# Neighbour sums from the upper halves in place, and row sums and counts spread through DRAM, in a graph attention and GRU kernel

## The chip, the cores and the metric

One core of one Trainium2 chip runs the whole kernel. The metric is the device time of one execution in microseconds (us), lower is better.

## The reference, cut to what matters

Two layers run over 8 graphs of 1024 nodes with 256 features. The first is masked attention with 8 heads of 32, an output projection, a residual and a normalisation (no scale yet). The second takes, for each node, the mean of its neighbours by edge label, a linear layer, a GRU cell and a normalisation.

```python
# layer 0, per graph
scores = einsum('bnhd,bmhd->bhnm', q, k) / sqrt(32), -inf where adj == 0
h = einsum('bhnm,bmhd->bnhd', softmax(scores), v) @ Wo + bo
x1 = layernorm(h + x) * gamma + beta
# layer 1, per graph
weight = (adj == label) / (sum(adj == label, -1) + 1e-8)      # labels 1..4; here adj is 0 or 1
agg = einsum('dbmn,bnh->bmdh', weight, x1)
out = relu(agg @ Wd.T + bd)
r = sigmoid(out @ Wri.T + bri + x1 @ Wrh.T + brh); z likewise
n = tanh(out @ Wni.T + bni + r * (x1 @ Wnh.T + bnh))
y = layernorm((1 - z) * n + z * x1) * gamma + beta
```

## The kernel before

All of it is written by hand: one program per engine, ordered by semaphores, with no scheduler. Each graph has two stages. **Stage A** (`phase_a`) is the attention. Its 32 steps are numbered q = 0 to 31: four quarters j (two groups of four heads by two halves of the nodes) times eight tiles t of 128 keys. In a step TensorE makes turned scores for two pairs of heads into the PSUM areas SP (L527), ScalarE takes their exponential into `probs` (L856, the name `ground` in rows), VectorE takes the minimum with the edge matrix (L1143), and TensorE multiplies by the values two steps later (L551). `probs` has three slots and SP two, so TensorE can be ahead of ScalarE by one step only. Between the steps TensorE has further work, written at fixed q: the four projections of queries and keys for the next graph as eight pieces at `PROJECT_AT` (L449; ScalarE and VectorE split each into an upper and a lower part one step later, L823 and L1063), the neighbour counts at q = 6 (L577), and what the change touches (below).

**Stage B** (`phase_b`) takes the output projection (`attended`), the residual and normalisation (`add_x`, `norm`), the neighbour sums (`neighbours`), and the GRU of this graph. In between stand the 64 score tiles of the next graph (`score_tiles`): TensorE L422, VectorE L1182 (adds the mask and takes the row maximum), ScalarE L885 (exponential with the row sum). These row sums, inverted, are `rowsum`, one column per head and tile of nodes.

Three things matter for the change.

- The attention output of a quarter, features on partitions, is multiplied by `recb` (L1096, `normalise`), in which each head's inverse row sums lie along the free axis and stand alike on 32 partitions. They get there by 16 matmuls per quarter (L568: a column of `rowsum` broadcast to 32 columns as weights, times the identity) into bank GB[3], and a copy by ScalarE (L866). Likewise `recip` for the neighbour sums (L1207): 4 matmuls per half (L496, `turn_counts`) and a copy (L837). `recb` is the upper half of `recip`.
- The neighbour sums are edge matrix (0 or 2^60, bf16) times x1, with x1 as three bf16 parts. Part one is a rounded copy `x1a` (first half by ScalarE L971, second by VectorE L1125), the rest is made by GpSimd (L1435), its rounded copy `x1b` by ScalarE (L902), and the last part `x1c` by GpSimd (L1441). In `neighbours` each part is the stationary operand (L613, names `turned` and `x1c`).
- All DMAs of the attention stage go through SyncE's one queue in the order of `sync_program`: x and xT, two tiles of the adjacency, and then the projected queries and keys, moved into the stacked layout by `move_part`, 12 or 24 transfers each time.

## Time and profile before

| what | value |
|---|---|
| median of 3 runs | 2082.17 us (2081.67 to 2082.32) |
| the profiled execution | 2079.33 us, span 2077.8 us |
| busy, share of the span | PE 88%, PEld 42%, VectorE (DVE) 80%, ScalarE (ACT) 68%, GpSimd (POOL) 12% |
| mean granted TensorE clock | 0.938 of 2.4 GHz |
| DMA traffic | 156.29 MB, mean 75 GB/s |

PE is TensorE's multiplying and PEld its loading of weights, which overlaps it. The modelled end of a matmul makes PE look fuller than it is; what TensorE costs is better read from the distance between the starts of its weight loads. In a row of the timeline the numbers are its start and length; "x8" is a run of eight instructions, and brackets at the end hold the engine's idle time before it and what ended it.

### The profile page before, as it was taken

The page shows a single profiled execution, that of the slowest core. Times are in us where ns is not written, and L with a number is a line of the kernel's source. Part 1 is how long each engine was busy: PE and PEld are TensorE (multiplying, and loading weights), DVE is VectorE, ACT ScalarE, POOL GpSimd, SP SyncE. Part 2 cuts the span into 40 slices and gives each one's busy share as a digit, 9 for nine tenths or more (in the row PEclk, how much of TensorE's full clock was granted, in tenths as well). Part 3 has the DMA queues.
Part 4 walks back from the last instruction along what each step waited for, and adds up shares of the span by engine and source line. Part 5 has one row for each costly group of instructions (what it writes and reads, how often), then busy time and mean ns, then how long its engine had stood idle before and what let it go on. Part 6 is the DMA issues. An engine that isn't in the chain of part 4 may idle for free. (4 is left out here: it accounts for less than half of the span.)

```text
span 2077.8 us, 24065 instructions
## 1 busy us (share of the span) xinstructions
PE 1825.3 (88%) x8509; PEld 882.3 (42%) x8509; DVE 1668.7 (80%) x2474; ACT 1404.1 (68%) x2061; POOL 240.7 (12%) x174
## 2 busy tenths in 40 slices
PE   5579999899888998889997998989988999988995
PEld 3234454344443354433543445433544435443442
DVE  3688888888878887888888888789888888889923
ACT  2587668775777757777588766876677775877621
POOL 0000020120210111120201202012011102012012
PEclk8558999999999999999999999999999999999997
DMA  6411342213312333113320233212321133201000
GB/s 177 124 64 62 77 117 91 73 43 90 112 51 73 71 87 106 41 73 76 107 91 22 84 86 100 86 72 54 89 102 61 63 87 96 101 22 32 1 21 21
DMA packets 61437, 156.29 MB, mean 75 GB/s; under 512 B 11633, under 2 KB 23410, under 8 KB 61298
## 3 DMA queue, kind: packets, MB, share of 16 engines
q1 hardware_dynamic: 56834, 137.94, 23.2%
q0 software_dynamic: 4480, 16.78, 2.2%
q8 instruction: 68, 1.11, 0.2%
q14 instruction: 55, 0.45, 0.1%
HBM read 87.31 MB, written 17.04 MB: 50 GB/s over the span
## 5 line engine op out<-in xcount | busy, mean ns | idle before, releaser
L885 ACT ACTIVATE scores<-scores,negmax 128x1024 f32<-128x1024 f32 x512 | 585.9, 1145 | 276.9 <-DVE negmax L1182 275.8
L1182 DVE CUSTOM_DVE_ANT_0 scores<-SP,bias 128x1024 f32<-128x1024 f32 x512 | 615.8, 1222 | 149.3 <-PE SP L422 111.8
L1143 DVE TENSOR_TENSOR ground<-ground,edge 128x1024 f32<-128x1024 f32 x512 | 621.4, 1267 | 85.9 <-ACT ground L856 85.5
L856 ACT ACTIVATE ground<-SP 128x1024 f32<-128x1024 f32 x512 | 497.6, 1028 | 230.1 <-PE SP L527 227.2
L422 PE MATMUL SP<-kst,qst 96*128 96x512 f32 x1024 | 446.6, 531 | 128.7 <-DVE negmax L1182 116.3
L527 PE MATMUL SP<-qst,kst 97*128 97x512 f32 x1024 | 366.9, 467 | 15.7 <-ACT ground L856 15.3
L422 PEld LDWEIGHTS SP<-kst,qst 96*128 96x128 f32 x1024 | 193.4, 207 | 329.9 <-DVE negmax L1182 216.4
L551 PE MATMUL GB<-ground,vals 128*32 128x512 f32 x2048 | 283.1, 626 | 11.2 <-DVE ground L1143 11.2
L527 PEld LDWEIGHTS SP<-qst,kst 97*128 97x128 f32 x1024 | 175.3, 197 | 235.3 <-ACT ground L856 180.7
L613 PE MATMUL GB<-edge,turned 128*128 128x512 bf16 x512 | 128.0, 393 | 3.8 <-ACT turned L971 3.3
L1402 POOL TENSOR_SCALAR small<-mv 128x4 f32<-128x4 f32 x16 | 9.7, 607 | 909.1 <-DVE mv L1076 909.1
L1424 POOL TENSOR_SCALAR small<-mv 128x4 f32<-128x4 f32 x16 | 4.2, 260 | 827.4 <-DVE mv L1115 827.4
L885 ACT ACTIVATION_READ_ACCUMULATOR scores<-scores,negmax 128x1 f32 x512 | 95.9, 187 | 0.0
L551 PEld LDWEIGHTS GB<-ground,vals 128*32 128x32 f32 x2048 | 41.0, 109 | 109.5 <-DVE ground L1143 61.2
L709 PE MATMUL GB<-ground,wd 128*128 128x512 f32 x128 | 63.3, 619 | 20.0 <-ACT ground L915 20.0
L449 PE MATMUL GB<-xT,w_q 128*128 128x512 f32 x128 | 65.9, 642 | 12.7 <-PEq L266 12.3
L613 PEld LDWEIGHTS GB<-edge,turned 128*128 128x128 bf16 x512 | 46.1, 101 | 70.2 <-issue 24.7
L613 PE MATMUL GB<-edge,x1c 128*128 128x512 bf16 x256 | 66.6, 401 | 1.9 <-POOL x1c L1441 1.9
L721 PE MATMUL GB<-ground,w_nh 128*128 128x512 f32 x128 | 60.9, 598 | 6.9 <-ACT ground L929 6.9
L1216 DVE SCALAR_TENSOR_TENSOR ground<-ground 128x512 f32<-128x512 f32 x32 | 24.3, 758 | 52.7 <-ACT ground L946 52.7
L721 PE MATMUL GB<-ground,w_ni 128*128 128x512 f32 x128 | 66.4, 644 | 0.0
L489 PE MATMUL GB<-w_o,turned 128*128 128x256 f32 x256 | 63.8, 392 | 0.0
(127 smaller groups left out, 1999.0 us busy)
## 6 DMA issues: line engine op xcount, KB each, us to landing
adj_n<-in_adj SPq DMA_DIRECT2D x64, 512.0 KB, 3.7
kst<-adj_t SPq DMA_DIRECT2D x128, 128.0 KB, 2.4
turned<-in_adjT SPq DMA_DIRECT2D x32, 512.0 KB, 4.4
qst<-scores SPq DMA_DIRECT2D x96, 128.0 KB, 2.4
xT<-in_xT SPq DMA_DIRECT2D x8, 1024.0 KB, 7.8
kst<-x1c SPq DMA_DIRECT2D x64, 128.0 KB, 2.4
qst<-final SPq DMA_DIRECT2D x128, 64.0 KB, 2.0
adj_t<-in_adjT SPq DMA_DIRECT2D x16, 512.0 KB, 4.5
```

What stands on the lines that cost most here:

```text
L422: last = pe.matmul(SP[r % 2][:, mh * HALF:(mh + 1) * HALF], qst[g][0:KROWS, h % GH, t * P:(t + 1) * P], kst[g][0:KROWS, h % GH, mh * HALF: ...
L449: last = pe.matmul(GB[bank][:, :], w0["qk"[k]][:, c, g * P:(g + 1) * P], xT[:, c, nh * HALF:(nh + 1) * HALF], start=(c == 0), stop=(c == D ...
L489: last = pe.matmul(GB[bank][:, t * D:(t + 1) * D], hT[i // 2][:, c, (2 * (i % 2) + t) * P:(2 * (i % 2) + t + 1) * P], w0["o"][:, c, :], st ...
L527: last = pe.matmul(SP[p % 2][:, e * HALF:(e + 1) * HALF], kst[g][0:SROW + 1, h, t * P:(t + 1) * P], qst[g][0:SROW + 1, h, nh * HALF:(nh + ...
L551: last = pe.matmul(GB[k % 2][h * HD:(h + 1) * HD, :], vals[:, tw, f:f + HD], probs[w % PSLOTS][:, h, :], start=(tw == 0), stop=(tw == NT - 1))
L613: mm = pe.matmul(GB[2 + dh][:, :], part[:, dh * P:(dh + 1) * P], edge[:, 4 * e + k, mh * HALF:(mh + 1) * HALF], start=(first and k == 0), ...
L709: last = pe.matmul(GB[2 + oh][:, :], wd[:, c, oh * P:(oh + 1) * P], aggT[mh][:, c, :], start=(c == 0), stop=(c == DC - 1))
L721: mm = pe.matmul(GB[bank][:, :], w1[w][:, c, o], v[:, c, :], start=(first and c == 0), stop=(last and c == DC - 1))
L856: act.activation(probs[q % PSLOTS][:, 2 * hp:2 * hp + 2, :], SP[p % 2][:, :].rearrange("p (h n) -> p h n", h=2), ACT.Exp).then_inc(s["prob ...
L885: act.activation(scores[u % SLOTS][:, :], scores[u % SLOTS][:, :], ACT.Exp, scale=-1.0, bias=negmax[:, h, t:t + 1], accum_out=rowsum[:, h, ...
L1143: dve.tensor_tensor(tile, tile, bc(edge[:, t, j % NH * HALF:(j % NH + 1) * HALF], [P, 2, HALF]), ALU.min).then_inc(s["prob_masked"], 1)
L1182: dve.tensor_tensor_reduce(out=scores[u % SLOTS][:, :], in0=SP[ring(u) % 2][:, :], in1=bias[t % BIAS_SLOTS][:, :], scale=-1.0, scalar=-NEG ...
```

## The change

The bf16 copies `x1a` and `x1b` are gone. The upper 16 bits of an f32 number are a bf16 number, truncated instead of rounded, so `upper()` views every second bf16 of x1 and of `rest`: `neighbours` loads these views as weights, with a step of 4 bytes, and GpSimd subtracts them. Waits on the copies become waits on `normed` and `rest_made`, and since `rest` is now read until the sums end, `reset_gate(0)` waits for them.

Row sums and counts are turned once per graph by one transpose each (q = 1 and q = 8), copied by ScalarE as 64x128 and 8x128 into idle parts of `bias`, saved to DRAM by SyncE, and read back with a partition broadcast: four transfers of 32 partitions x 2 KB for each quarter (`spread_sums`), one of 128 x 2 KB for each half of the counts (`spread_counts`). The counts are made at q = 5 and inverted at q = 6 instead of 6 and 8. GB[3] being free earlier, the projections alternate between banks 2 and 3, and `attended(0)` now waits for the last low part.

```diff
@@ names for the new buffers and views
+        sums_dram = nc.dram_tensor("sums_scratch", (H * NT, P), F32, kind="Internal").ap()
+        counts_dram = nc.dram_tensor("counts_scratch", (NT, P), F32, kind="Internal").ap()
+        sums_rows = bias[3][0:H * NT, 0:2 * P].bitcast(F32)
+        counts_rows = bias[2][0:NT, 0:2 * P].bitcast(F32)
-        x1a = [turned[:, nh, 0, :].bitcast(BF16).rearrange("p (t d) -> p t d", t=4) for nh in range(NH)]
-        x1b = [turned[:, nh, 1, :].bitcast(BF16).rearrange("p (t d) -> p t d", t=4) for nh in range(NH)]
+        def upper(ap):
+            return ap.bitcast(BF16)[:, 1::2] if len(ap.shape) == 2 else ap.bitcast(BF16)[:, :, 1::2]
@@ SyncE
+                def save_turned(name, dram, rows):
+                    sp.wait_ge(s[f"{name}_sb"], up(f"{name}_sb", 1))
+                    sp.dma_start(dram, rows).then_inc(s[f"{name}_out"], 16)
+                def spread_sums(j):
+                    g, nh = j // NH, j % NH
+                    if j > 0:
+                        sp.wait_ge(s["att_sb"], up("att_sb", j))
+                    for h in range(GH):
+                        row = (g * GH + h) * NT + 4 * nh
+                        sp.dma_start(recb[h * HD:(h + 1) * HD, :], sums_dram[row:row + 4, :].rearrange("t n -> (t n)").partition_broadcast(HD)
+                                     ).then_inc(s["rec_in"], 16)
...
+                    save_turned("sums", sums_dram, sums_rows)
+                    sp.wait_ge(s["sums_out"], up("sums_out", 16))
...
+                    spread_sums(0)
+                    save_turned("counts", counts_dram, counts_rows)
+                    sp.wait_ge(s["counts_out"], up("counts_out", 16))
+                    spread_counts(0)
+                    spread_sums(1)
+                    if more_to_come:
                         sp.wait_ge(s["st_ps"], up("st_ps", PAIRS // 2))
                         for k in range(2):
                             move_part(0, k)
-                        move_second()
+                    spread_sums(2)
+                    if more_to_come:
+                        sp.wait_ge(s["st_ps"], up("st_ps", 3 * PAIRS // 4))
+                        move_part(1, 0, slice(0, HALF))
+                    spread_sums(3)
+                    if more_to_come:
+                        sp.wait_ge(s["st_ps"], up("st_ps", PAIRS))
+                        move_part(1, 1)
+                        move_part(1, 0, slice(HALF, N))
+                    spread_counts(1)
@@ TensorE
-                    if update and i > 0:
-                        pe.wait_ge(s["lo_made"], up("lo_made", i))
-                    elif i > 1:
+                    if i == 1 and update:
+                        pe.wait_ge(s["counts_sb"], up("counts_sb", 1))
+                    if i > 1:
                         pe.wait_ge(s["lo_made"], up("lo_made", i - 1))
-                    bank = 2 if update else 2 + i % 2
+                    bank = 2 + i % 2
@@ attended(i), i == 0
-                        pe.wait_ge(s["rec_sb"], up("rec_sb", 4))
-                    if i == 1 and prepare:
-                        pe.wait_ge(s["lo_made"], up("lo_made", 8))
+                        if prepare:
+                            pe.wait_ge(s["lo_made"], up("lo_made", 8))
+                    def turn_sums():
+                        pe.wait_ge(s["recsum_made"], up("recsum_made", 0))
+                        if before:
+                            pe.wait_ge(s["nh_sb"], up("nh_sb", 0))
+                        pe.transpose(GB[3][0:H * NT, 0:P], rowsum[:, :, :].rearrange("p h t -> p (h t)"), ident[:, :]).then_inc(s["sums_ps"], 1)
+                    def turn_counts():
+                        pe.wait_ge(s["recip_made"], up("recip_made", 1))
+                        pe.transpose(GB[3][0:NT, 0:P], counts[:, :], ident[:, :]).then_inc(s["counts_ps"], 1)
@@ neighbours
-                        part = x1c[:, 4 * e + k, :] if x == 2 else (x1a, x1b)[x][e][:, k, :]
-                        mm = pe.matmul(GB[2 + dh][:, :], part[:, dh * P:(dh + 1) * P], edge[:, 4 * e + k, mh * HALF:(mh + 1) * HALF],
+                        part = (x1, rest, x1c)[x][:, 4 * e + k, dh * P:(dh + 1) * P]
+                        mm = pe.matmul(GB[2 + dh][:, :], part if x == 2 else upper(part), edge[:, 4 * e + k, mh * HALF:(mh + 1) * HALF],
@@ VectorE, normalise and norm
-                    dve.wait_ge(s["rec_sb"], up("rec_sb", j + 1))
+                    dve.wait_ge(s["rec_in"], up("rec_in", 16 * GH * (j + 1)))
-                        for i in range(4):
-                            dve.tensor_scalar(x1a[1][:, i, :], x1[:, 4 + i, :], mv[:, 4 + i, 0:1], rstd[:, 4 + i:5 + i],
-                                              ALU.subtract, ALU.mult).then_inc(s["x1a_late"], 1)
@@ GpSimd
-                            pool.wait_ge(s["x1a_made"], up("x1a_made", 1))
-                        pool.tensor_tensor(rest[:, half, :], x1[:, half, :], x1a[e], ALU.subtract).then_inc(s["rest_made"], 1)
+                        pool.tensor_tensor(rest[:, half, :], x1[:, half, :], upper(x1[:, half, :]), ALU.subtract).then_inc(s["rest_made"], 1)
-                        pool.wait_ge(s["x1b_made"], up("x1b_made", e + 1))
+                        pool.wait_ge(s["rest_made"], up("rest_made", e + 1))
-                        pool.tensor_tensor(x1c[:, half, :], rest[:, half, :], x1b[e], ALU.subtract).then_inc(s["x1c_made"], 1)
+                        pool.tensor_tensor(x1c[:, half, :], rest[:, half, :], upper(rest[:, half, :]), ALU.subtract).then_inc(s["x1c_made"], 1)
```

The first place is TensorE in stage A of the first graph, from the projection at q = 11 to the turning of the counts at q = 13. SP0 and SP1 are the two score areas, GB1 to GB3 banks, `ground` is `probs`. Before:

```order
L449 MATMUL GB2<-xT,w_q 128x512 x2
L527 MATMUL SP0<-qst0,kst0 128x512 x2
L527 MATMUL SP1<-qst0,kst0 128x512 x2
L551 MATMUL GB1<-ground,vals 32x512 x4
L568 MATMUL GB3<-ident,rowsum 32x128 x16
L527 MATMUL SP0<-qst0,kst0 128x512 x2
L527 MATMUL SP1<-qst0,kst0 128x512 x2
L551 MATMUL GB1<-ground,vals 32x512 x4
L496 MATMUL GB3<-ident,counts 128x128 x4
```

With the change, from the same projection on to the next:

```order
L490 MATMUL GB3<-xT,w_q 128x512 x2
L564 MATMUL SP0<-qst0,kst0 128x512 x2
L564 MATMUL SP1<-qst0,kst0 128x512 x2
L587 MATMUL GB1<-ground,vals 32x512 x4
L564 MATMUL SP0<-qst0,kst0 128x512 x2
L564 MATMUL SP1<-qst0,kst0 128x512 x2
L587 MATMUL GB1<-ground,vals 32x512 x4
L564 MATMUL SP0<-qst0,kst0 128x512 x2
L564 MATMUL SP1<-qst0,kst0 128x512 x2
L587 MATMUL GB1<-ground,vals 32x512 x4
L490 MATMUL GB2<-xT,w_k 128x512 x2
```

The 16 matmuls of the row sums and the 4 of the counts are gone from between the steps. The projections keep their places and change banks.

The second place is VectorE in stage B of the first graph, from the first half of the normalisation to the first score tile behind the second half (`turned` is `x1a`; the rows marked ISA are the score tile and its row maximum). Before:

```order
L1130 TENSOR_SCALAR x1<-x1,mv,rstd 128x256 x4
L1182 ISA scores1,negmax<-SP1,bias0 128x1024
L1182 ISA negmax 128x1
L1125 TENSOR_SCALAR turned<-x1,mv,rstd 128x256 x4
L1130 TENSOR_SCALAR x1<-x1,mv,rstd 128x256 x4
L1175 TENSOR_SCALAR bias1<-adj_n1 128x1024
L1182 ISA scores0,negmax<-SP0,bias1 128x1024
L1182 ISA negmax 128x1
```

With the change:

```order
L1134 TENSOR_SCALAR x1<-x1,mv,rstd 128x256 x4
L1186 ISA scores1,negmax<-SP1,bias0 128x1024
L1186 ISA negmax 128x1
L1134 TENSOR_SCALAR x1<-x1,mv,rstd 128x256 x4
L1179 TENSOR_SCALAR bias1<-adj_n1 128x1024
L1186 ISA scores0,negmax<-SP0,bias1 128x1024
L1186 ISA negmax 128x1
```

The four instructions that wrote `x1a` are gone, and the second half of x1 is normalised right behind the score tile.

## Rows read from the trace of the kernel before

**Rows 1.** The counts' instructions, one line of the source, all graphs: first and last start.
```profile
L577 PE MATMUL GB<-ones,edge x512: 163/163/178, 181.4 to 1894.2; 128*128 128x2 bf16 x171
```

**Rows 2.** Busy time by stage of the fourth graph, with clock, DMA share, GB/s.
```profile
core 0: us, PE busy (x) PEld busy (x) DVE busy (x) ACT busy (x) POOL busy (x), PEclk, DMA share, GB/s
901.47:1003.07 101.60, 98.64 (x641) 42.09 (x640) 89.75 (x95) 68.90 (x81) 10.73 (x7) 0.97 0.31 85
1003.07:1037.90 34.83, 31.64 (x134) 19.97 (x135) 29.68 (x58) 20.65 (x34) 12.67 (x9) 0.95 0.45 133
```

**Rows 3.** VectorE's largest group in stage A of the fourth graph, by line.
```profile
L1143 DVE TENSOR_TENSOR ground<-ground,edge 128x1024 f32<-128x1024 f32 x64 | 78.2, 1274 | 10.4 <-ACT ground L856 10.4
```

**Rows 4.** Timeline, fourth graph, a step without further work.
```profile
949.34 0.16 PEld L551 LDWEIGHTS GB<-ground,vals 128*32 128x32 f32 x8 [0.36 <-DVE ground L1143]
950.68 4.63 DVE L1143 TENSOR_TENSOR ground<-ground,edge 128x1024 f32<-128x1024 f32 x4
951.75 0.16 PEld L551 LDWEIGHTS GB<-ground,vals 128*32 128x32 f32 x8 [0.36 <-issue]
956.35 2.37 DVE L1143 TENSOR_TENSOR ground<-ground,edge 128x1024 f32<-128x1024 f32 x2 [1.04 <-ACT ground L856]
```

**Rows 5.** Timeline, third quarter: row sums, a projection, and VectorE behind them.
```profile
960.80 0.13 PEld L568 LDWEIGHTS GB<-ident,rowsum 128*32 128x32 f32 x4 [0.30 <-issue]
962.22 0.30 PEld L449 LDWEIGHTS GB<-xT,w_q 128*128 128x128 f32 x2 [0.20 <-issue]
965.83 2.36 DVE L1143 TENSOR_TENSOR ground<-ground,edge 128x1024 f32<-128x1024 f32 x2 [1.32 <-ACT ground L856]
```

**Rows 6.** Timeline, the counts' first half turned, and VectorE behind it.
```profile
941.12 0.97 PEld L496 LDWEIGHTS GB<-ident,counts 128*128 128x128 f32 x8 [2.09 <-issue]
942.01 0.76 PEld L527 LDWEIGHTS SP<-qst,kst 97*128 97x128 f32 x4
943.89 2.36 DVE L1143 TENSOR_TENSOR ground<-ground,edge 128x1024 f32<-128x1024 f32 x2 [0.90 <-ACT ground L856]
```

**Rows 7.** Groups by line and shape, whole span: us busy, mean ns.
```profile
L496 PE MATMUL GB<-ident,counts 128*128 128x128 f32 x128 | 17.5, 279 | 9.7 <-ACT recip L866 9.7
L866 ACT ACTIVATE recip<-GB 128x512 f32<-128x512 f32 x32 | 19.3, 603 | 0.0
L902 ACT ACTIVATE turned<-ground 128x1024 bf16<-128x1024 f32 x16 | 16.7, 1043 | 4.4 <-POOL ground L1435 4.4
L613 PEld LDWEIGHTS GB<-edge,turned 128*128 128x128 bf16 x512 | 46.1, 101 | 70.2 <-issue 24.7 <-DVE ground L1207 1.9 <-DVE turned L1125 0.9
L489 PEld LDWEIGHTS GB<-w_o,turned 128*128 128x128 f32 x256 | 46.0, 189 | 12.2 <-issue 7.3
```

**Rows 8.** Timeline, fourth graph, the start of stage B.
```profile
1012.01 1.35 DVE L1130 TENSOR_SCALAR x<-x,mv,rstd 128x256 f32<-128x256 f32 x4
1014.42 1.38 DVE L1125 TENSOR_SCALAR turned<-x,mv,rstd 128x256 bf16<-128x256 f32 x4
1015.52 2.27 POOL L1435 TENSOR_TENSOR ground<-x,turned 128x1024 f32<-128x1024 f32 x1 [1.92 <-issue]
1015.71 3.20 DVE L1130 TENSOR_SCALAR x<-x,mv,rstd 128x256 f32<-128x256 f32 x4
1016.74 1.90 PE L613 MATMUL GB<-edge,turned 128*128 128x512 bf16 x8
```

**Rows 9.** Timeline, SyncE's moves and the third quarter's scaling.
```profile
966.35 0.59 SPq L287 DMA_DIRECT2D kst<-x1c  x1
985.82 0.69 DVE L1096 TENSOR_TENSOR turned<-GB,recip 128x512 f32<-128x512 f32 x1
```

**Rows 10.** DMA issues: KB each, median us to landing.
```profile
kst<-adj_t SPq DMA_DIRECT2D x128, 128.0 KB, 2.4
```

**Rows 11.** Timeline, the last graph: part one of x1, GpSimd's last part, TensorE behind it.
```profile
1974.33 1.06 ACT L971 ACTIVATE turned<-x 128x1024 bf16<-128x1024 f32 x1 [11.91 <-DVE x L1130]
1983.43 2.71 PE L613 MATMUL GB<-edge,x1c 128*128 128x512 bf16 x8 [1.95 <-POOL x1c L1441]
```

245 lines of the change are left out of this document (103 added, 142 removed).

## The prediction

> **What bounds the kernel now.** I read the counts' instructions first, since they stand once in each graph: seven periods from 181.4 to 1894.2 us give 244.7 us a graph [rows 1]. Then busy time by stage for one middle graph. In stage A (101.6 us) TensorE shows 98.6 us of work and VectorE 89.75; VectorE thus stands idle for 11.85 us [rows 2]. Nearly all of that, 10.4 us, is in front of its minimum, waiting for ScalarE's exponential [rows 3], and ScalarE itself has only 68.9 us of work [rows 2]: it waits for TensorE's scores. So the two engines share the stage. In a step with nothing between, TensorE needs 2.41 us (from 949.34 to 951.75) and VectorE 2.3 (half of 4.63), and VectorE has no gap; whatever TensorE does beside the steps opens one, 1.04 us behind a lone projection [rows 4]. Where a row sum group and a projection come together the gap is 1.32 us although VectorE was behind by a scaling [rows 5], and behind the counts it is 0.90 us [rows 6]. The reader is to see in these gaps, and not in TensorE's 98.6 us, what TensorE's extra work costs.
>
> In the first 35 us of stage B VectorE has 29.7 us of work and TensorE 31.6 [rows 2]; there the second half of the normalisation is late, as shown below. The rest of stage B isn't touched.
>
> **Stage A, removed.** A row sum group holds TensorE from its first weight load to the next one's, 960.80 to 962.22, 1.42 us [rows 5]; four in a graph are 5.7. Turning the first half of the counts takes 0.89 us (941.12 to 942.01) [rows 6] and waits before it 9.7 / 8 = 1.2 us for ScalarE's copy out of GB[3] [rows 7]. Added are two transposes of 128 columns; one instruction of this size takes 0.28 us [rows 7], so 0.6. TensorE gets back 5.7 + 0.9 - 0.6 = 6.0 us without the wait, 7.2 with it. ScalarE gets back five copies of 0.6 us [rows 7] for two small ones; it has slack and this counts for nothing by itself, only for shorter waits of TensorE.
>
> What of this reaches the end is bounded by VectorE's gaps, 11.85 us. The gap behind a lone projection stays. Of eight projections I take five as open, with 1.04 us each, since after the others VectorE has other work to catch up with (the scaling of a quarter, the final normalisation): 5.2 us. At the start and the end of the stage I leave another 1.4. So 11.85 - 5.2 - 1.4 = 5.2 us can close, which is less than the 6.0 that TensorE frees. Against it stands the new wait of attended(0) for the last low part: TensorE stops at q = 30 with the scores of q = 31 behind it. No row prices it; it lies between nothing and the gap of a projection, 1.04, and I take 0.4, near the lower end, since the same wait stood one step later before. Stage A gives 4.8 us a graph. Bounds: 7.2 if all of TensorE's time comes through; 2.4, half of mine, if VectorE's backlog swallows more of it.
>
> **Stage A, added on the queue.** SyncE issues a move in 0.59 us, and the moves of the first group end at 966.35 + 0.59 = 966.9 [rows 9]. Behind them now stand the four transfers for the third quarter: 4 x 0.59 and 2.4 us to land, by the row of a 128 KB move, twice their size [rows 10], so 971.8. VectorE wants them at 985.82 [rows 9]. The cover is 14 us. For the first quarter the transfers stand behind the 3 MB loads of the stage's start, and the scaling comes a third of the stage later. I cost them at nothing; when the cover is gone, each late microsecond is one of VectorE's, and behind the scaling wait the minima of the next step. The new waits of the queue (sums, counts, att_sb) all stand ahead of moves which wait for later steps anyway.
>
> **Stage B.** VectorE's four instructions for the second half take 1.35 us undisturbed, as for the first half at 1012.01, but 3.20 us from 1015.71 on, ending at 1018.91, while GpSimd's subtraction holds from 1015.52 to 1017.79 [rows 8]. Behind them wait the mask of the next tile and every score tile. The change takes away the 1.38 us for `x1a` ahead of them [rows 8], and the subtraction no longer waits for ScalarE's copy, so it starts earlier too. If GpSimd is not in the way the half ends at 1014.42 + 1.35 = 1015.8, a gain of 3.1 us. If it starts just ahead of VectorE, it holds until 1014.4 + 2.27 = 1016.7, and the remaining 1.1 us (1018.91 - 1017.79) follow: 1017.8, a gain of 1.1. GpSimd has its own second rstd to make before the subtraction, so its start lies between, and I take 1.9. TensorE's second half of the counts (0.9 us) and ScalarE's copies (two of L902 with 1.04 us and the first `x1a`) [rows 7] go too; TensorE has some idle time here, so I count 0.3. Together 2.2 us a graph, bounds 1.1 and 3.1.
>
> The Trainium skill says (SBUF — State Buffer, "SBUF: two separate sides") that VectorE and GpSimd share one pair of ports as an exclusive lock, held for the whole instruction by whoever starts first. The trace agrees, with 3.20 us instead of 1.35. By that rule the earlier subtraction still stands in VectorE's way and the gain is my 1.9; without a lock it would be 3.1 and the whole time 8 us lower.
>
> **Strided weights.** 64 loads per graph now step by 4 bytes. Before they take 101 ns; loads of f32, which step by 4 bytes as well, take 189 [rows 7]. Eight matmuls of the sums take 1.90 us, so 0.21 to 0.24 each [rows 8], and a load overlaps the matmul ahead. Even 189 ns stays below. Nothing, then; with nothing hidden it would be 64 x 0.19 = 12.1 us a graph.
>
> **The last graph** has no projections and no score tiles. In stage A little is left to close; I take 1. Then the chain is bare: ScalarE's `x1a`, 1.06 us, lies on it, and TensorE waits 1.95 us for GpSimd's last part [rows 11]. Both go: 1 + 1.06 + 1.95 = 4.
>
> **The sum.** Seven graphs with 4.8 + 2.2 = 7.0 us make 49, and 4 of the last make 53. The profiled execution took 2079.33 us, so 2026.3 for one like it; the median of the runs is 2.84 us above it, so 2029. The lower bound: 7 x (7.2 + 3.1) + 6 = 78, 2004. The upper: 7 x (2.4 + 1.1) + 1 = 25.5, 2057.
>
> **The rivals.**
>
> 1. VectorE bounds stage A, and the backlog takes nearly all. For it: its 89.75 us of 101.6, and the first 30 us of the stage in which TensorE's work hides behind it. Against it: the gaps of 0.90 and 1.32 us right behind the removed groups. With 1 us a graph in stage A and 1.1 in stage B it saves 8 x 2.1 = 17 us: 2065.
> 2. Nothing to measure, because stage B's ring of score tiles takes back what is gained ahead of it: 2078 to 2086. Against it: its waits end on VectorE, which starts the tiles earlier.
> 3. Slower: the strided loads are not hidden. For it: the load grows toward the 189 ns of f32. It decides when more than 53 / 512 = 0.10 us of each load shows; with all of 0.19 it costs 97 us, less 53: 2126. Against it: the same 189 ns are hidden behind f32 matmuls now. The skill (TensorE: Matmul & The Clock Gate, "Weight-path perf modes") says the fast load reads 32 bits at a time, two bf16; with every second one unwanted the load would take twice its 101 ns, 0.2 us, which is just inside a matmul.
> 4. Slower: a quarter's transfers come late. More than 14 us of delay would have to come first; then each graph stalls, and 10 us in each make 8 x 10 - 53, so 2109.
> 5. More than the sum: ScalarE's lost copies close projection gaps as well, below 2004.
>
> **Chances and numbers.** My forecast, savings of 25 to 78 us, 0.62; rival 1 0.18; rival 2 0.05; rival 3 0.08; rival 4 0.03; rival 5 0.04. A change of 0.2%, 4 us, can be told from none. Faster 0.62 + 0.18 + 0.04 = 0.84, the same 0.05, slower 0.11. The range takes my forecast and the nearer half of rival 1: 2004 to 2062.
>
> **What would show it.** In the changed profile: stage A 96 to 97 us long, with VectorE's idle time near 7 us and gaps of 1 us left behind lone projections; no minimum waiting for a DMA; the scaling of each quarter without a wait for its transfers; attended(0) behind the last low part by half a microsecond; in stage B the second half of x1 done 1.9 us sooner after the first, still slowed by GpSimd; starts of the sums' matmuls 0.21 us apart as before, with loads longer than 101 ns or not. I am wrong if TensorE's starts in the sums spread, if a scaling waits for its DMA, or if the gaps move from the removed groups to the next step.

## The result, and the profile after

In four runs side by side on one chip the changed kernel takes **2003.47 us** (median; 2002.63 to 2004.37) where the kernel before takes 2082.24 (2081.67 to 2086.45): ratio 0.9618, 95% interval 0.9601 to 0.9634. It is 79 us faster; forecast were 53, and 2003.47 lies just outside the range of 2004 to 2062. The profiled executions take 2004.37 and 2079.33 us, 75 apart, and what follows accounts for these.

To see where the time went I cut each graph of both traces at three instructions of VectorE: the first minimum, the fourth scaling (`normalise(3)`, 964.83 us below), and the first scaling of the neighbour sums (`agg_in(0, 0)`, 992.75). Busy time by these three stretches, fourth graph of the changed kernel:

```profile
core 0: us, PE busy (x) PEld busy (x) DVE busy (x) ACT busy (x) POOL busy (x), PEclk, DMA share, GB/s
867.19:964.83 97.64, 95.06 (x507) 37.57 (x506) 89.95 (x96) 66.70 (x78) 10.97 (x7) 0.97 0.38 104
964.83:992.75 27.92, 27.12 (x119) 17.20 (x120) 24.43 (x51) 15.64 (x26) 11.62 (x9) 1.00 0.58 168
992.75:1102.67 109.92, 95.63 (x298) 47.98 (x297) 89.13 (x162) 87.48 (x148) 7.21 (x5) 0.97 0.16 54
```

The same cuts of the same graph of the kernel before, behind stage A, whose 101.60 us are in [rows 2]:

```profile
1003.08:1035.53 32.45, 29.66 (x127) 18.86 (x128) 27.31 (x55) 18.88 (x31) 12.67 (x9) 0.95 0.48 142
1035.53:1143.78 108.25, 93.98 (x298) 47.57 (x297) 89.14 (x162) 87.27 (x148) 7.20 (x5) 0.98 0.16 55
```

I call the stretches A, B1 and B2. B1 holds nearly all of the change in stage B. B2 has of it the strided weights of the second half of the sums and one wait of ScalarE (`reset_gate(0)`); that these cost nothing there is shown below. Added up over seven graphs, from the starts of these instructions:

| us in seven graphs | A | B1 | B2 | together |
|---|---|---|---|---|
| before | 715.7 | 232.1 | 764.8 | 1712.6 |
| changed | 681.3 | 195.5 | 767.8 | 1644.6 |
| saved | 34.4 | 36.6 | -3.0 | 68.0 |

The last graph gives 6.4 more (2.9 in A, 3.5 in B1) and the rest of the 75 lies ahead of the first and behind the last cut. **A is as forecast, 4.9 us a graph for 4.8. B1 gives 5.2 for 2.2.** There is the miss. The fourth graph alone, from which the forecast was read, gives 4.0 in A (101.60 to 97.64): leaving out the first, A is 101.6 to 103.0 us long before the change and 97.5 to 97.7 with it.

Groups of the changed kernel that answer to [rows 3] and [rows 7], by shape:

```profile
L1147 DVE TENSOR_TENSOR ground<-ground,edge 128x1024 f32<-128x1024 f32 x512 | 621.2, 1266 | 46.2 <-ACT ground L889 45.3
L1436 POOL TENSOR_TENSOR ground<-x 128x1024 f32<-128x1024 f32 x16 | 32.9, 2059 | 9.6 <-DVE x L1134 9.6
L1442 POOL TENSOR_TENSOR x1c<-ground 128x1024 bf16<-128x1024 f32 x16 | 29.9, 1891 | 0.0
L652 PEld LDWEIGHTS GB<-edge,x1c 128*128 128x128 bf16 x256 | 23.3, 98 | 31.4 <-issue 5.7 <-POOL x1c L1442 0.7
L652 PEld LDWEIGHTS GB<-edge,x 128*128 128x128 bf16 x256 | 22.7, 98 | 35.8 <-issue 9.3 <-DVE ground L1211 1.9 <-DVE x L1134 1.7
```

Strided weights load in 98 ns, like the dense ones of `x1c` in the row above them, and not in the 0.2 us that the prediction worked out for a doubled load: rival 3 is out. The broadcasts land in time, and no scaling waits for them. DMA issues with KB each and the median us to landing:

```profile
recip<-sums_scratch SPq DMA_DIRECT2D x128, 64.0 KB, 2.0
recip<-counts_scratch SPq DMA_DIRECT2D x16, 256.0 KB, 3.6
```

VectorE's gaps in A (changed kernel, timeline, idle time in the brackets). The two behind lone projections at q = 17 and 23 stayed as forecast; the first is new (0.17 at this place before the change, where the clock was back at the upper level sooner: 0.79 as a mean of the stage's first 8 us, now 0.57):

```profile
877.84 2.36 DVE L1147 TENSOR_TENSOR ground<-ground,edge 128x1024 f32<-128x1024 f32 x2 [1.27 <-ACT ground L889]
920.00 2.36 DVE L1147 TENSOR_TENSOR ground<-ground,edge 128x1024 f32<-128x1024 f32 x2 [1.05 <-ACT ground L889]
937.21 2.36 DVE L1147 TENSOR_TENSOR ground<-ground,edge 128x1024 f32<-128x1024 f32 x2 [1.04 <-ACT ground L889]
```

Now B1, which answers to [rows 8]. VectorE in the changed kernel, both halves of the normalisation, then the second and the third mask:

```profile
973.76 1.35 DVE L1134 TENSOR_SCALAR x<-x,mv,rstd 128x256 f32<-128x256 f32 x4
976.17 2.17 DVE L1134 TENSOR_SCALAR x<-x,mv,rstd 128x256 f32<-128x256 f32 x4
978.26 0.68 DVE L1179 TENSOR_SCALAR bias<-adj_n 128x1024 bf16<-128x1024 int32 x1
984.39 0.69 DVE L1179 TENSOR_SCALAR bias<-adj_n 128x1024 bf16<-128x1024 int32 x1
```

GpSimd beside it, without a pause for ScalarE, and done at 984.39, just when the third mask starts:

```profile
975.33 1.89 POOL L1436 TENSOR_TENSOR ground<-x 128x1024 f32<-128x1024 f32 x1
978.42 2.27 POOL L1436 TENSOR_TENSOR ground<-x 128x1024 f32<-128x1024 f32 x1 [1.20 <-DVE x L1134]
980.65 3.74 POOL L1442 TENSOR_TENSOR x1c<-ground 128x1024 bf16<-128x1024 f32 x2
```

In the kernel before, fifth graph (fourth scaling at 1246.55), the same third mask, and GpSimd's last part, which had waited for ScalarE's copies:

```profile
1268.89 2.44 DVE L1175 TENSOR_SCALAR bias<-adj_n 128x1024 bf16<-128x1024 int32 x1
```

```profile
1266.55 4.24 POOL L1441 TENSOR_TENSOR x1c<-ground,turned 128x1024 bf16<-128x1024 f32 x2 [1.58 <-ACT turned L902]
```

The mask takes 2.44 us instead of 0.69: it ends at 1271.33, 0.54 behind GpSimd's end at 1270.79. TensorE waits 2.73 us for the score tile behind it. In the fourth graph the price is of another kind. TensorE:

```profile
1020.83 0.73 PE L422 MATMUL SP<-kst,qst 96*128 96x512 f32 x2 [1.72 <-DVE negmax L1182]
1021.41 3.23 PE L613 MATMUL GB<-edge,turned 128*128 128x512 bf16 x8
1024.08 1.83 PE L422 MATMUL SP<-kst,qst 96*128 96x512 f32 x4
```

Its clock there (the column PEclk, 1.00 being 2.4 GHz and 0.50 1.2 GHz):

```profile
1019.08:1021.08 2.00, 0.28 (x2) 0.25 (x2) 1.97 (x4) 0.27 (x1) 2.00 (x1) 1.00 0.22 51
1021.08:1023.08 2.00, 2.00 (x7) 0.72 (x7) 1.73 (x3) 2.00 (x4) 0.42 (x2) 0.69 0.97 334
1023.08:1025.08 2.00, 2.00 (x6) 1.19 (x5) 0.35 (x2) 2.00 (x4) 2.00 (x1) 0.50 0.34 139
```

And VectorE, which then waits for TensorE and meets only the end of GpSimd's part:

```profile
1025.47 1.23 DVE L1182 CUSTOM_DVE_ANT_0 scores<-SP,bias 128x1024 f32<-128x1024 f32 x1 [2.04 <-PE SP L422]
1026.62 1.24 DVE L1175 TENSOR_SCALAR bias<-adj_n 128x1024 bf16<-128x1024 int32 x1
```

Behind the wait of 1.72 us the clock is at the lower level, eight matmuls take 3.23 us instead of 1.90 [rows 8], and the mask, being later, is held only 0.55 us. Both graphs are 32.45 us long; where the mask is held for long and the clock falls behind TensorE's wait as well, B1 is 34.1 (second, third and sixth graph). In the fifth graph TensorE waits the same 1.72 us and the clock does not fall: the eight matmuls take 1.90 us. I had seen GpSimd in VectorE's way at the normalisation, and neither of these.

### The profile page after: what moved, and what is told of

The parts are those of the page before. It is cut to its first block and busy times, and to the rows that moved or that the text cites. A ratio compares the mean times of both kernels' runs of the same rounds, so it can differ in the third digit from the quotient of the medians.

```text
span 2002.7 us, 21809 instructions
## 1 busy us (share of the span) xinstructions
PE 1781.3 (89%) x7373; PEld 834.2 (42%) x7373; DVE 1642.5 (82%) x2442; ACT 1361.8 (68%) x2005; POOL 234.2 (12%) x174
## 5 line engine op out<-in xcount | busy, mean ns | idle before, releaser
L911 ACT ACTIVATION_READ_ACCUMULATOR scores<-scores,negmax 128x1 f32 x512 | 95.8, 187 | 0.0
L742 PE MATMUL GB<-ground,wd 128*128 128x512 f32 x128 | 71.0, 684 | 20.0 <-ACT ground L935 20.0
L754 PE MATMUL GB<-ground,w_ni 128*128 128x512 f32 x128 | 71.5, 687 | 0.0
L652 PE MATMUL GB<-edge,x 128*128 128x512 bf16 x256 | 60.9, 381 | 4.4 <-DVE x L1134 4.4
L490 PE MATMUL GB<-xT,w_k 128*128 128x512 f32 x128 | 62.8, 616 | 0.0
L652 PE MATMUL GB<-edge,ground 128*128 128x512 bf16 x256 | 62.2, 381 | 0.0
```

The lines of the kernel that those rows point to most:

```text
L490: last = pe.matmul(GB[bank][:, :], w0["qk"[k]][:, c, g * P:(g + 1) * P], xT[:, c, nh * HALF:(nh + 1) * HALF], start=(c == 0), stop=(c == D ...
L652: mm = pe.matmul(GB[2 + dh][:, :], part if x == 2 else upper(part), edge[:, 4 * e + k, mh * HALF:(mh + 1) * HALF], start=(first and k == 0 ...
L742: last = pe.matmul(GB[2 + oh][:, :], wd[:, c, oh * P:(oh + 1) * P], aggT[mh][:, c, :], start=(c == 0), stop=(c == DC - 1))
L754: mm = pe.matmul(GB[bank][:, :], w1[w][:, c, o], v[:, c, :], start=(first and c == 0), stop=(last and c == DC - 1))
L911: act.activation(scores[u % SLOTS][:, :], scores[u % SLOTS][:, :], ACT.Exp, scale=-1.0, bias=negmax[:, h, t:t + 1], accum_out=rowsum[:, h, ...
```

## The experiments

Each kernel stands against the kernel before in five or more rounds on one chip; between experiments I compare the ratios, or the stages of the profiled executions. Four kernels split the change.

**In place only** (`upper()` and its waits; sums and counts still by TensorE), **DRAM only** (the reverse), **second half only** (x1a's second half read in place, all other copies kept), and **counts turned again** (the changed kernel with the counts' second half turned by TensorE in stage B as well, result unused):

```diff
+                    pe.matmul(GB[0][:, i * P:(i + 1) * P], counts[:, 4 + i:5 + i].broadcast_to([P, P]), ident[:, :], ...)   # i = 0 to 3, before score_tiles(1)
```

Expected: 

> The kernel before with the neighbour part of the change alone: upper halves of x1 and of the rest in place, row sums and counts still turned by TensorE. The changed kernel saved 5.2 us a graph between the last scaling and the first neighbour sum, where 2.2 were forecast. Theory R (ring): what makes VectorE's normalisation late is paid twice, once on VectorE and once more when TensorE, which had waited for VectorE, lets VectorE wait. Then nearly all of the 5.2 comes from this part: 4.5 x 7 + 3 = 34, so 2048, and stage A stays 102 us. Rival C (counts): the missing 3 us come from TensorE's second half of the counts, which this kernel keeps: 2.2 x 7 + 3 = 18, so 2064.

> The changed kernel with the bf16 copies of x1 and of the rest put back: only row sums and counts go through DRAM. Theory R: stage A keeps its whole gain, 4.9 x 7 + 3 = 37, and stage B little more than the 0.9 us of TensorE's counts at most, 0 to 6 in all: 2039 to 2045. Rival C: stage B gains 3 us a graph here, 21 more: 2024. With the first run it tells whether the parts add up to 79.

> The kernel before, and of the in-place reading only the second half of part one of x1: VectorE's four instructions for x1a are gone (1.38 us), the first half's copy and both copies of the rest stay on ScalarE. Theory R: VectorE's 1.4 us directly and something of the same size in front of a later tile, 2.5 to 3.5 us a graph: 2056 to 2064. Rival S (ScalarE): the copies on ScalarE are what makes the tiles late; then this gives its 1.4 x 8 = 11 only: 2071.

> The changed kernel with the four matmuls for the second half of the counts back at their place in stage B (into GB[0]; their result is not used, 0.9 us of TensorE a graph). Theory R: TensorE has little slack there, so between nothing and their own 0.9 us a graph: 2003.5 to 2010. Rival C: 3 us a graph, 2024.

Measured:

| kernel | us | ratio, 95% | A | B1 | B2 |
|---|---|---|---|---|---|
| in place only | 2058.66 | 0.9867 (0.9845 to 0.989) | 721.6 | 200.2 | 774.0 |
| DRAM only | 2049.02 | 0.9832 (0.9813 to 0.9851) | 681.3 | 228.8 | 775.6 |
| second half only | 2074.99 | 0.9959 (0.9945 to 0.9972) | 720.0 | 217.9 | 768.1 |
| counts turned again | 2027.0 | 0.9725 (0.9705 to 0.9744) | 681.7 | 200.2 | 784.2 |

The saving in stage A is the DRAM part's alone (681.3, as in the whole), that in B1 the in-place part's but for 4.8 us (200.2 against 195.5). Turning the counts again costs 4.8, 0.68 us a graph, in the changed kernel; in the kernel before, where VectorE is late anyway, their removal is worth less (232.1 to 228.8). Of the 0.68 only 0.33 are TensorE's own: so much the first graph loses (28.27 us for 27.94), where the third mask still takes 0.69 us. In the other six (28.66 us for 27.92) it takes 1.09, beside GpSimd's issue of the DMA that saves x1 (1230.89 to 1231.88 in the fifth graph, the mask from 1231.28 on). By their ratios the parts save 63 us and the whole 79. In B1 they nearly add up (35.2 for 36.6). A is 5.9 us longer in the first part, and B2 is 9.2 and 10.8 us longer in the parts and 3.0 in the whole: there the difference lies. "Counts turned again" shows it most: 0.7 us more in each B1 and 16.4 us more in B2, in seven graphs, though its B2 is the changed kernel's, instruction by instruction. With the second half alone in place the mask still takes 2.40 us.

So the totals that I expected (2048, 2039 to 2045, 2003.5 to 2010) were missed by 4 to 17 us, while the stages came as theory R had them: B1 4.5 us a graph shorter in the first, A 4.9 in the second. The last comes out near the 2024 of rival C, but not for rival C's reason, which wanted 3 us a graph in B1. "Second half only" is nearer to rival S (2071) than to theory R. It keeps ScalarE's copies; in the fourth graph GpSimd waits 0.32 us for one of them, and its last part ends at 1023.66, in the middle of the mask (1021.83 to 1024.23).

**Moving GpSimd and filling waits.** First GpSimd's subtraction is put behind both halves of the normalisation, in the changed kernel; then unused matmuls go into TensorE's waits, in the kernel before and in the changed one:

```diff
@@ rest behind both halves
-                        pool.wait_ge(s["normed"], up("normed", 4 * (e + 1)))
+                        pool.wait_ge(s["normed"], up("normed", NT))
@@ filled waits: before in B1 (12); changed in B2 ahead of wd (20); changed at the end of B2 (6, 5) and the start of A (9)
+                    for i in range(count): pe.matmul(GB[bank][:, i % 4 * P:(i % 4 + 1) * P], ident[:, :], ident[:, :], start=True, stop=True)
```

> The changed kernel, but GpSimd's first subtraction waits until both halves of x1 are normalised. In the changed kernel the second half takes VectorE 2.17 us where 1.35 us is free, with GpSimd's subtraction beside it. Lock theory, first part: the half takes 1.38 us, the stretch from the scaling to the first neighbour sums is 0.8 us shorter (27.9 to 27.1), 6 us over seven graphs, 1998. Lock theory, second part: GpSimd's four subtractions (1.9 us each) now all lie about 2 us later, so its last one reaches past 19 us, where the next mask of VectorE begins, and the mask takes up to 1.7 us more than its 0.69; then the stretch gets longer by up to 0.9 us, 6 us in all, 2009. Theory without a lock: no instruction of VectorE changes its length, 2003.

> The kernel before, with 12 further matmuls of 128 columns on TensorE (about 1.3 us, result unused) in the wait of 1.72 us that stands 16 us behind the scaling. Behind this wait the granted clock is at the lower of its two levels for about 4 us, and eight matmuls of the neighbour sums take 3.23 us instead of 1.90, four of a score tile 1.83 instead of 1.28. Clock theory (the wait is what the clock falls after, and part of what the change gained in stage B is that it has no such wait): the clock stays at the upper level, VectorE's wait of 2.04 us shrinks to 0.3, and the stretch is 1.7 us shorter (32.4 to 30.7), 12 us over seven graphs, 2070, although work was added. It may be less where the mask then meets GpSimd. Plain theory (the gain was VectorE's and GpSimd's time alone): nothing or slower, 2082 to 2091.

> The changed kernel, with 20 further matmuls of 128 columns (2.2 us, result unused) in TensorE's wait of 2.77 us ahead of the linear layer's second half, in the part of stage B that the change does not touch. Behind this wait the granted clock is at the lower level for 3.4 us and four matmuls take 3.67 us instead of 1.88. Clock theory: the clock does not fall there, the rest of stage B is up to 2.2 us a graph shorter (109.9 to 108 or below), up to 15 us in all, 1988; by as much less as VectorE has its own work there. Plain theory: nothing where the wait covers the added work, 2003, or slower by what it does not cover.

> The changed kernel, with 6, 5 and 9 further matmuls of 128 columns (0.7, 0.6 and 1.0 us, results unused) in three waits of TensorE (0.78, 0.75 and 1.23 us) at the end of stage B and the start of stage A. Behind them the granted clock is at the lower level for about 7 us, the first of stage A. Clock theory: those 7 us run at the upper level; what it gives is bounded by VectorE, which has its own work there, so 0 to 3 us a graph, 1982 to 2003, and the gap of 1.27 us in front of VectorE's minimum at q = 4 closes. Plain theory: nothing, or slower by 0.1 to 0.5 us a graph, 2003 to 2007.

Measured: rest behind both halves **2030.2** (0.9747, 0.9731 to 0.9762), before with a filled wait **2082.63** (0.9991, 0.9977 to 1.0004), filled wait late **2006.42** (0.9653, 0.9628 to 0.9679), filled at the start of A **2003.11** (0.9616, 0.9601 to 0.963).

The first shows the lock and its price. VectorE and then GpSimd, fifth graph:

```profile
1224.07 1.38 DVE L1134 TENSOR_SCALAR x<-x,mv,rstd 128x256 f32<-128x256 f32 x4
1229.06 1.22 DVE L1186 CUSTOM_DVE_ANT_0 scores<-SP,bias 128x1024 f32<-128x1024 f32 x1
1231.73 2.18 DVE L1179 TENSOR_SCALAR bias<-adj_n 128x1024 bf16<-128x1024 int32 x1
```

```profile
1229.62 3.74 POOL L1442 TENSOR_TENSOR x1c<-ground 128x1024 bf16<-128x1024 f32 x2
```

The half runs free (1.38 us instead of 2.17) and the mask is held (2.18 instead of 0.69) until GpSimd ends at 1233.36; B1 goes to 28.85 us in five graphs, as the second part of the lock theory said, and to 30.5 in the first two, where the clock falls in it too. The score tile at 1229.06 runs beside GpSimd at its usual 1.22. The Trainium skill (SBUF — State Buffer, "SBUF: two separate sides") says that of VectorE's instructions only those in a two-port mode or with two SBUF inputs need the shared pair; the trace agrees, since the tile reads PSUM and one SBUF operand. B2, though, takes 781.9 us instead of 767.8, and so the whole is 27 us slower and not 6.

In the kernel before, the filled wait kept the clock at the upper level (the eight matmuls took 1.90 us), but the added matmuls took 0.22 us each where I had reckoned with 0.11: a matmul of f32 operands stands in the trace as two records, so that 20 of them are "x40" below. VectorE then met the lock (mask 2.22 us) and TensorE a wait of 2.06, behind which the clock fell after all in four graphs of seven. Nothing was gained (B1 32.5 us where it did not fall, 34.1 where it did). In B2 of the changed kernel the same. In the fourth graph, first TensorE's matmuls of the linear layer (`wd`) behind the wait of 2.77 us as they are, and then the 20 that fill it:

```profile
1051.82 3.67 PE L742 MATMUL GB<-ground,wd 128*128 128x512 f32 x4 [2.77 <-ACT ground L935]
```

```profile
1050.07 4.63 PE L513 MATMUL GB<-ident 128*128 128x128 f32 x40
```

Behind the 20 the same four records of `wd` take 1.88 us. At the start of A the fill lifts the clock of the first 8 us from 0.57 to 1.00, the first of these rows being the changed kernel's and the second the experiment's:

```profile
867.19:875.19 8.00, 7.84 (x28) 2.76 (x27) 7.87 (x9) 5.59 (x7) 0.00 (x0) 0.57 1.01 374
```

```profile
867.39:875.39 8.00, 7.20 (x44) 3.37 (x46) 8.00 (x10) 6.30 (x8) 0.00 (x0) 1.00 0.98 363
```

The gap of 1.27 us at 877.84 closes, as expected, and yet A gets only 0.2 us shorter: VectorE's minima find gaps of 0.23 and 1.04 us further on (902.79 and 911.39) where the changed kernel has none, and its idle time ahead of them goes from 5.8 to 5.6 us. The clock falls a second time there, 27.7 us into the stage.

**Fills of the right size, and the banks.** Ten matmuls ahead of `wd`; these and 8 in B2's next long wait, in the changed kernel and in the kernel before; and attended(0) in bank 2 and attended(1) in bank 3:

```diff
-                    bank = 3 - i % 2
+                    bank = 2 + i % 2      # and the wait for lo_made 8 moves from attended(0) to attended(1); attended(0) waits for lo_made 7
```

> As the run that filled the late wait, but with 10 matmuls instead of 20: they took 0.22 us each there, not the 0.11 reckoned with, so that 4.46 us of them stood in a wait of 2.77 and put the next matmuls off by 1.7 us, about what the upper clock gave back (1.88 us instead of 3.67). Ten take 2.2 us and fit. Clock theory: the clock stays at the upper level there, TensorE is 1.8 us ahead in each of seven graphs, the rest of stage B goes from 109.9 to 108.1 and the whole to 1991; if the 1.9 us wait for VectorE further on takes it up, between that and 2003. Plain theory (work in a wait neither costs nor gives): 2003.

> As the run before it, and 8 matmuls (1.8 us) in the second long wait of the untouched part, 1.93 us for VectorE between two score tiles of the third gate block, behind which the clock falls a second time (3.46 us instead of 1.88). Clock theory: no fall is left in the whole stretch, 106.5 to 108 instead of 109.9, 1980 to 1991. Plain theory: 2003. A third possibility, that the fall only comes at another wait later, gives 2003 too, but with the clock at the lower level elsewhere in the stretch.

> The kernel before with the same two waits filled. There the untouched stretch is 108.3 us long in four graphs and 111.2 to 112.4 in the others, by where the clock falls. Clock theory: it becomes the same in all graphs and as long as in the changed kernel with both filled; with 106.5 to 108 for all seven (their sum now is 765 us) the whole is 9 to 20 us shorter, 2063 to 2074, and the change alone is then worth 83 us or less. Plain theory: 2083.

> The changed kernel with the two banks of the first two attended tiles exchanged, so that the first no longer waits for the last low part; the second does, as before the change. It tests the 0.4 us a graph that the prediction took for this wait. If it was right: stage A 0.4 us shorter, 3 us in all, 2000. If the wait (at most 1.4 us of issue ahead of it, most of which stood before the change too) hides behind VectorE's minima: 2003. Since every shift moves the places at which the clock falls in the untouched part, up to 20 us more is possible, and then that part is longer and not stage A.

Measured: fill one wait **2003.36** (0.9636, 0.9623 to 0.9649), fill two **2013.53** (0.9681, 0.9668 to 0.9695), before with two filled **2096.53** (1.0083, 1.0069 to 1.0097), banks **2006.95** (0.9658, 0.9639 to 0.9677).

The fill of one wait went as neither theory had it. The clock stays up at `wd`, and falls later, behind three waits in a row (timeline of TensorE, fifth graph):

```profile
1306.41 0.72 PE L463 MATMUL SP<-kst,qst 96*128 96x512 f32 x2 [1.52 <-DVE negmax L1194]
1307.55 0.73 PE L463 MATMUL SP<-kst,qst 96*128 96x512 f32 x2 [0.42 <-DVE negmax L1194]
1309.50 0.39 PE L476 MATMUL SP<-ident,shift_r 128*32 128x128 f32 x1 [1.22 <-DVE negmax L1194]
1309.69 3.51 PE L762 MATMUL GB<-ground,w_zi 128*128 128x512 f32 x4
```

B2 is 109.8 us, for 109.9 without it. The two fills together were badly built: the second waited for ScalarE's copy of `hidden`, TensorE stood 3.76 us for it, and the two kernels that have both fills say nothing of what the clock would have given. The banks give 0.5 to 0.7 us of A in five graphs of the seven (96.96 to 97.19 instead of 97.51 to 97.68), near the 0.4 of the forecast, and one graph of 100.25 takes it back. This is the trace of an execution of 2003.44 us; two of the five took 2011.63 and 2012.36, and no profile shows why.

**Lock and clock apart, in the kernel before.** 6 matmuls in the wait of B1; GpSimd's last part held until the third mask is made; both. And in the changed kernel the subtraction behind both halves with its last part held in the same way:

```diff
                     for e in range(2):
                         half = slice(4 * e, 4 * e + 4)
...
+                        if prepare and e == 0:      # e == 1 in the changed kernel
+                            pool.wait_ge(s["bias_made"], up("bias_made", 3))
                         pool.tensor_tensor(x1c[:, half, :], ...)
```

> The kernel before, with 6 matmuls of 128 columns (0.22 us each, 1.3 us, result unused) in the wait of 1.72 us behind the first neighbour sums. With 12 they took 2.6 us, the clock stayed at the upper level, VectorE ran on sooner, met GpSimd at the mask (2.2 us instead of 1.2), and the clock fell 8 us later. Clock theory: behind the filled wait the eight matmuls of the sums take 1.9 us instead of 3.2 and VectorE waits 0.3 us instead of 2.0; the mask then begins at 22 us and stands in GpSimd's way until 24.2, so that only 0.5 to 0.7 us of the 1.7 are left, and nothing where the clock falls behind the next wait: 30.7 (clock alone) to 32.4 (all taken back). Lock theory alone: 32.4 as before, the mask decides. Whole: 2070 to 2083.

> The kernel before, with GpSimd's last part held until the third mask of VectorE is made, about 3 to 4 us later; TensorE needs it only at 26.7 and 29.8 us. Lock theory: the mask takes 0.69 us instead of 1.24 or 2.44, the stretch is 0.55 us shorter in the graphs of 32.4 and 1.7 in those of 34.1, 31.9 to 32.4 in all; 7 us in sum, if GpSimd doesn't then stand in the way of the mask after it. Clock theory: the sums still run at the lower level (3.2 us). Whole: 2075, and by the untouched part up to 15 us either way.

> The kernel before with both edits. If both causes are real and are what the forecast left out: 32.4 less 1.7 less 0.55 makes 30.2 us for the stretch in every graph, where the changed kernel has 27.9; the rest, 2.3, is the second half of the normalisation. Over seven graphs 231.9 become 211, 21 us, 2062. If the two stand for one cause, the second edit adds nothing to the first.

> The changed kernel with GpSimd's first subtraction behind both halves of the normalisation, as in the run that gave 28.85 us, and its last subtraction held until the third mask is made. Lock theory: the half takes 1.38 us instead of 2.17 and the mask 0.7 instead of 2.2, the stretch 27.1 instead of 27.9, 5.5 us over seven graphs. Whole 1998 if the untouched part keeps its 109.9 us a graph, up to 2016 if it goes to 112.5 as it did there. Without a lock the stretch stays at 28.8.

Measured (the profiled execution of the last ran with a mean clock of 0.897 instead of 0.94, so its stretches are left out):

| kernel | us | ratio, 95% | A | B1 | B2 |
|---|---|---|---|---|---|
| before, wait filled | 2093.78 | 1.0042 (1.0029 to 1.0055) | 714.1 | 241.2 | 770.9 |
| before, last part behind mask | 2062.56 | 0.9888 (0.987 to 0.9906) | 718.5 | 219.4 | 757.6 |
| before, both | 2062.55 | 0.9889 (0.9871 to 0.9907) | 718.1 | 218.2 | 762.6 |
| changed, no lock | 2005.33 | 0.9608 (0.9591 to 0.9625) | | | |

**One wait more on GpSimd makes the kernel before 22 us faster;** between the profiled executions it is 18.4, of which 12.7 are B1 and 7.2 B2, while A loses 2.8. VectorE and GpSimd there, fifth graph:

```profile
1256.30 1.22 DVE L1182 CUSTOM_DVE_ANT_0 scores<-SP,bias 128x1024 f32<-128x1024 f32 x1 [0.85 <-PE SP L422]
1257.45 0.69 DVE L1175 TENSOR_SCALAR bias<-adj_n 128x1024 bf16<-128x1024 int32 x1
```

```profile
1258.31 4.23 POOL L1443 TENSOR_TENSOR x1c<-ground,turned 128x1024 bf16<-128x1024 f32 x2 [4.78 <-DVE bias L1175]
```

The mask takes 0.69 us, TensorE's wait behind it is 1.21 instead of 2.73, and B1 is 31.2 us in all graphs but the first. In these six the clock no longer falls in B1, although TensorE still waits 1.72 us at the same place, and the fill adds nothing (31.17). The first graph is 32.38 us long, and there the clock stands alone: the mask is free, the clock falls behind the wait of 1.72 us, and eight matmuls take 3.57 us.

```profile
282.36 0.78 PE L422 MATMUL SP<-kst,qst 96*128 96x512 f32 x2 [1.72 <-DVE negmax L1182]
282.94 3.57 PE L613 MATMUL GB<-edge,turned 128*128 128x512 bf16 x8
288.17 0.69 DVE L1175 TENSOR_SCALAR bias<-adj_n 128x1024 bf16<-128x1024 int32 x1
```

With this wait filled as well ("before, both") the first graph is 31.17 us too. So the lock and the clock are two causes, of about the same price, and they hide each other:

| B1 of the kernel before | clock stays up | clock falls in B1 |
|---|---|---|
| mask free (with the added wait) | 31.16 | 32.38 |
| mask held 1.75 us | 32.46 | 34.1 |
| mask held 0.55 us, since VectorE comes late | | 32.44 |

Either alone costs 1.2 to 1.3 us and not the 1.7 that I expected of the clock, and both cost 2.9 where the clock falls behind the wait that the lock makes, but 1.3 where it falls ahead of it. Without the lock the clock fell in one graph of seven instead of six; why it then stays up behind the same wait of 1.72 us is not shown. With the lock left in, the fill makes B1 35.5 us in every second graph from the third on, and the kernel takes 2093.78 us where 2070 to 2083 was expected. Its TensorE in such a one:

```profile
1272.87 1.22 PE L422 MATMUL SP<-kst,qst 96*128 96x512 f32 x2 [2.69 <-DVE negmax L1191]
1275.19 2.34 PE L618 MATMUL GB<-edge,x1c 128*128 128x512 bf16 x5 [0.22 <-issue]
```

For both edits together I had expected 2062 and measured 2062.55, by luck: the seven B1 should have been 211 us and are 218.2, and the rest came from B2 and elsewhere.

In the changed kernel the lock on the second half is worth nothing that can be told: without it, and with the mask free (0.69 us in the profile), the time is 2005.33 us where 1998 was expected; VectorE, sooner done with the half, then waits for TensorE's next tile (0.59 us in the run above with the subtraction behind both halves).

**A version that beats both.** The gaps behind lone projections, moved to where VectorE is behind; then with the banks and the filled start of A as well:

```diff
-PROJECT_AT = (8, 11, 14, 17, 20, 23, 26, 28)
+PROJECT_AT = (8, 9, 11, 12, 15, 19, 23, 28)
```

> The changed kernel with the projections at q = 8, 9, 11, 12, 15, 19, 23 and 28 instead of 8, 11, 14, 17, 20, 23, 26 and 28. Changed as it is, VectorE has gaps of 1.04 us behind the projections at 17, 23 and 26 and 0.45 behind that at 20, and none from q = 8 to 16, where its minima are behind (four took 8.44 us, with GpSimd's final scaling beside them). If the backlog there hides a projection, two gaps go and stage A is 1 to 2 us shorter, 96.5 to 95.6 instead of 97.65: 7 to 14 us in all, 1990 to 1997. If TensorE is itself the bound there, the gaps only move to the steps behind: 2003. Slower, if the later steps then find two projections close together with no backlog: 2010. The untouched part can add up to 15 us by where the clock falls.

> As the run before it, with the banks of the first attended tiles exchanged (0.5 us a graph of stage A alone) and the three short waits at the stage's start filled (0.2 us a graph alone). If the three act at different places, stage A is 95 us or so, 0.7 us a graph less than in the run before it, 5 us in all. If VectorE is the bound from end to end by then, it is the same.

Measured: **1984.53** (0.9558, 0.9533 to 0.9583) and **1981.41** (0.9542, 0.9517 to 0.9567). A is 95.8 to 96.2 us a graph, then 93.8 to 94.6 behind the first. Busy time of one such A, where it stood at 97.64 us:

```profile
859.51:953.55 94.04, 91.83 (x508) 36.76 (x507) 89.51 (x95) 67.36 (x78) 10.96 (x7) 1.00 0.39 107
```

Between the profiled executions the first of them is 16.0 us shorter than the changed kernel, of which 9.6 are A and 6.1 B2, which came to 108.2 us in six graphs, so a good third comes from code that the edit does not touch. In the second the banks and the fills give 1.1 to 2.2 us more of A, more than their 0.7 alone, and B2 is 110.1 again. The two intervals overlap, but the two ran in the same rounds, and the slowest execution of the second (1981.60) is faster than the fastest of the first (1983.90).

## Why the prediction was wrong in size, point by point

- **Stage A, 4.8 us a graph.** Right: 4.9, and all of it from the sums and counts; in the fourth graph, whose rows I used, it is 4.0, and the stage is 97.6 us long where I had 96 to 97. "The gap behind a lone projection stays" holds, but for three of the eight (1.04 to 1.05 us) and, at 0.45, for a fourth, where I took five; the new gap at the start of the stage makes up for it. VectorE's idle time ahead of its minimum goes from 10.4 us a graph [rows 3] to 5.8, and all of its idle time from 11.85 to 97.64 - 89.95 = 7.7, near the 7 forecast. TensorE's 6.0 us no run measures by themselves. The wait of attended(0), 0.4, measured 0.5 to 0.7. But that these gaps *could* not close was in part a limit of where the projections stood, not of the engines: moved, they are 4.5 us instead of 5.8, and A lost another 1.7 behind the first graph.
- **Transfers and strided weights at nothing.** Right: 98 ns a load, no scaling waits.
- **Stage B, 2.2 us a graph. This is the step that failed;** B1 gave 5.2. The parts below were not all measured in the same kernel, and that they add up is argued and not shown. By terms: the second half of the normalisation ends 2.3 us sooner behind the scaling (13.5 against 15.8 us), where I took 1.9: right. TensorE's half of the counts, for which I took 0.3, is 0.33 by itself and 0.68 on the mean, since in six graphs it also pushes the third mask beside GpSimd's DMA issue. The term that I did not have is 12.7 / 7 = 1.8 us, from holding GpSimd's last part back in the kernel before: its lock on the third mask, and the clock's fall that comes and goes with it. The remaining 0.4 to 0.8, by which price of the counts is taken, I can't assign to one row. I asked what the lost copies of ScalarE free on ScalarE, and not that GpSimd waited for them and, being late, stood in VectorE's way a second time.
- **"The rest of stage B isn't touched."** Its code hardly is, but its length is: 108.2, 109.9, 111.2 or 112.5 us in single graphs, 757.6 to 784.2 us in seven graphs of different kernels. The strided weights are not the reason: with them B2 is 108.2 us in six graphs of "projections earlier", and without them 112.4 in four of "DRAM only". This made the change's two parts worth 63 us apart and 79 together. And it decides whether the total lies in the range: "counts turned again", with 0.7 us a graph more in B1, takes 2027.0 us, next to the 2029 of the forecast. Such a hit would have been luck, with the same term missing from B1.
- **The last graph, 4 us.** It was 6.4: 3.5 in B1, near the 3.0 that I had for its chain, and 2.9 in A where I took 1.
- **The rivals.** 1, 2, 3 and 4 are out. Rival 5 named the right side and the wrong place: the copies of ScalarE were it, but through GpSimd in stage B, not through projection gaps. The lower bound of 78 us took every term of mine at its best and so left no room for one that was missing.

The length of B2, in single graphs, goes with the places at which the granted clock falls to its lower level in it. I read them from the clock of 15 traces, all but those with filled waits in the middle of B2 and the one of clock 0.897; of their 105 graphs one is an exception (falls at 60.1, 84.0 and 111.3, 112.7 us):

| the clock falls, us behind the first scaling of the sums | B2, us |
|---|---|
| once, at 74.2 to 75.1 | 108.2 to 108.5 |
| at 58.5 to 60.1 and 75.5 to 77.1 | 109.6 to 110.1 |
| at 60.2 to 60.5 and 84.1 to 84.4 | 111.2 to 111.3 |
| at 58.0 to 58.5 and 85.4 to 85.8 | 112.4 to 112.7 |

Open: what decides between these. The clock does not fall behind each wait of TensorE: in the fourth graph of the kernel before it waits 2.76 us ahead of `wd` and the four records behind take 1.98 us, in the changed kernel 2.77 us, and they take 3.67. A fill moved the fall rather than ended it.

## What to carry to other kernels

When a copy goes away, follow not only its own engine but whoever waited for it, and see at what time that engine's work now lies beside VectorE's: an instruction of GpSimd that is two microseconds late can cost as much as one that is too many. Look for instructions of VectorE whose length varies (0.69, 1.24, 2.44 us for one mask); look at what GpSimd does beside each such row; one wait that moves it may end the collision. And where TensorE's clock falls in stretches that the change does not touch, parts of a change do not add up: compare stage by stage over all graphs, not the totals.

## What was unexpected of the hardware

- bf16 weights read with a step of 4 bytes load in 98 ns, dense ones in 98 too.
- GpSimd's subtraction of 128x1024 takes 1.89 us when its operands are a tile and a strided view of the same tile, where before it took 4.24 / 2 = 2.12 with a separate dense bf16 one.
- Unused work in a wait of TensorE holds the clock at the upper level (0.57 to 1.00 over 8 us, 3.67 to 1.88 us for four records), yet by itself it made no kernel faster: the fall or VectorE's gap came later, or VectorE met GpSimd. Only in the first graph of the kernel before, with the lock gone, did it give time back (32.38 to 31.17 us).
